# Moving the value products and the turned outputs between the halves of a head pair in a decoder layer

## The edit

In the pairs 2 to 13 the value product of the first half moves to the end of the second half, so that two stand there one after the other. The turned outputs `o0`, `o1`, `o2` and `o5` move from the second half of an even pair to the first half of the odd pair after it, ahead of the turned maxima; `o3` and `o4` stay where they were.

```diff
         for i in range(STEPS - 2):
-            v_after_t1[2 * i + 4] = f"o{i}"
+            if i in (NG - 1, NG):
+                v_after_t1[2 * i + 4] = f"o{i}"
+            else:
+                v_after_t0[2 * i + 5] = f"o{i}"
         v_after_t1[LAST - 1] = f"o{STEPS - 2}"
...
                 if r + 1 < LAST:
                     turn_negmax(r + 1)
-                if 2 <= r < LAST - 2:
-                    values(r // 2 - 1, 2 * (r % 2))
                 if r == LAST - 1:
                     values(STEPS - 2, 1)
                 scores_t(r, 1)
...
                 if 2 <= r < LAST - 2:
-                    values(r // 2 - 1, 2 * (r % 2) + 1)
+                    for k in range(2):
+                        values(r // 2 - 1, 2 * (r % 2) + k)
                 if r == LAST - 2:
                     values(STEPS - 2, 0)
```

## The computation

```python
# x: (2, 256, 128), context: (2, 512, 128), H = 16 heads of 16
x = layernorm(x + self_attention(x))
q, k, v = heads(x @ wq.T + bq), heads(ctx @ wk.T + bk), heads(ctx @ wv.T + bv)
s = where(mask == 0, -1e9, q @ k.T / 4)          # (2, 16, 256, 512)
x = layernorm(x + merge(softmax(s) @ v) @ wo.T + bo)
x = layernorm(x + experts(x))                    # 8 experts, top 2, and a shared one
```

## Where the time went without the edit

| | before |
|---|---|
| measured, median of 3 | 158.09 us (158.04 to 158.65) |
| the profiled execution, its time and its span | 157.97 us, 156.1 us |
| PE busy (TensorE matmuls) | 141.9 us (91%) |
| DVE busy (VectorE) | 120.3 us (77%) |
| ACT busy (ScalarE) | 107.2 us (69%) |
| POOL busy (GpSimd) | 53.0 us (34%) |
| value products, L838 | 256 matmuls, 19.2 us |
| row maxima, L1177 | 64, 41.5 us, 688 ns each |
| exponentials, L600 | 64, 34.8 us, 600 ns each |
| granted TensorE clock from 30 to 95 us | 1.00 |

### Profiler output for the unedited kernel

The page is one execution under the profiler, slowest core; times in us unless marked ns, Lnnn a source line. Parts: engine busy times, 40 slices in busy tenths (PEclk is TensorE's granted clock), DMA queues, the critical chain, the costliest instruction groups (busy, mean ns, idle before and its releaser), DMA issues.

```text
span 156.1 us, 3470 instructions
## 1 busy us (share of the span) xinstructions
PE 141.9 (91%) x1147; PEld 88.8 (57%) x1148; DVE 120.3 (77%) x339; ACT 107.2 (69%) x215; POOL 53.0 (34%) x95
## 2 busy tenths in 40 slices
PE   6997999988989999999988988999999899999760
PEld 5455676443423333333423358898888688899630
DVE  5888786999587888887897274789972998794982
ACT  3135779468595888687869778697798688968300
POOL 8077100115595795949594600201000000000201
PEclk9999999999999999999999999999999999999975
DMA  5960433750205233424240000520004300000011
GB/s 154 305 242 0 201 99 127 192 144 0 71 2 134 52 100 123 140 68 132 74 134 4 0 0 8 196 75 0 4 0 153 118 0 4 0 0 2 2 34 34
DMA packets 7203, 12.21 MB, mean 78 GB/s; under 512 B 825, under 2 KB 2962, under 8 KB 7186
## 3 DMA queue, kind: packets, MB, share of 16 engines
q1 hardware_dynamic: 7042, 11.93, 25.3%
q10 hardware_dynamic: 144, 0.07, 0.1%
HBM read 10.93 MB, written 1.06 MB: 77 GB/s over the span
## 4 chain that ended last, share of the span: by engine, by line
PE 51%; DVE 14%; issue 13%; POOL 9%; ACT 6%; DMA 5%; POOLq 1%; DVEq 0%; ACTq 0%
PE bank L949 13%; PE bank L973 12%; DVE region_j L1177 5%; PE bank L838 5%; PE bank L711 3%; PE bank L820 3%; PE bank L826 3%; PE bank L800 2%; POOL split L418 2%; PE bank L682 2%; DMA region_p<-weights 2%; PE bank L702 2%; DMA region_x<-x_t_w 2%; POOL qx L427 2%; PE bank L695 2%
## 5 line engine op out<-in xcount | busy, mean ns | idle before, releaser
L1177 DVE CUSTOM_DVE_ANT_0 region_j<-bank,mbias 128x512 bf16<-128x512 f32 x64 | 41.5, 688 | 9.7 <-PE bank L800 9.0
L600 ACT ACTIVATE region_p<-bank 128x512 f32<-128x512 f32 x64 | 34.8, 600 | 13.9 <-PE bank L826 13.6
L973 PE MATMUL bank<-h_parts,split 128*128 128x256 f32 (+1 forms) x156 | 32.0, 328 | 1.6 <-DVE h_parts L1332 1.6
L949 PE MATMUL bank<-x_parts,split 128*128 128x256 f32 (+1 forms) x156 | 31.6, 329 | 0.0
L973 PEld LDWEIGHTS bank<-h_parts,split 128*128 128x128 f32 x156 | 23.9, 189 | 5.2 <-DVE h_parts L1332 2.6
L949 PEld LDWEIGHTS bank<-x_parts,split 128*128 128x128 f32 x156 | 23.6, 189 | 3.1 <-issue 0.4
L402 POOL TENSOR_TENSOR rstd<-vare,row 128x2 f32<-128x2 f32 x6 | 4.7, 781 | 60.7 <-DVE vare L1123 60.7
L418 POOL TENSOR_TENSOR split<-raw,split 128x512 fp32r<-128x512 f32 x18 | 22.9, 1275 | 0.3 <-ACT split L503 0.2
L838 PE MATMUL bank<-region_p,vx 128*16 128x256 f32 x256 | 19.2, 384 | 0.0
L520 ACT ACTIVATE region_m<-bank,col 128x256 f32<-128x256 f32 (+1 forms) x26 | 13.6, 553 | 6.5 <-PE bank L949 6.5
L1332 DVE TENSOR_TENSOR h_parts<-region_p,h_parts 128x512 fp32r<-128x512 f32 x18 | 12.4, 689 | 4.5 <-ACT h_parts L530 4.1
(11 more groups left out here) (156 smaller groups left out, 211.3 us busy)
## 6 DMA issues: line engine op xcount, KB each, us to landing
raw<-w SPq DMA_DIRECT2D x18, 256.0 KB, 2.7
region_p<-weights SPq DMA_DIRECT2D x8, 256.0 KB, 3.7
heads<-region_p SPq DMA_DIRECT2D x1, 768.0 KB, 3.2
kx<-heads SPq DMA_DIRECT2D x12, 64.0 KB
region_p<-ctx_w SPq DMA_DIRECT2D x1, 640.0 KB, 5.6
kx<-heads SPq DMA_DIRECT2D x12, 48.0 KB
region_m<-mask SPq DMA_DIRECT2D x1, 512.0 KB, 7.0
region_x<-x_t_w SPq DMA_DIRECT2D x1, 320.0 KB, 2.9
```

The lines of the kernel that those rows point to most:

```text
L600: act.activation(pt[:, (2 * r + s) % (2 * GH), 512 * j:512 * j + 512], a_bank(("T", r, j, s))[:, :], ACT.Exp, scale=HEAD_SCALE).then_inc(a ...
L949: mm = pe.matmul(bank[s % 4][:, cols], lhs[2 * o][:, w], rhs[:, b:b + n, :].rearrange("p b n -> p (b n)"), start=(k == 0), stop=(k == 2))
L973: mm = pe.matmul(down_bank(g)[:, 0:width], lhs[2 * o + 1][:, (hc + i) * P:(hc + i + 1) * P], rhs[:, s % SLOTS, i * width:(i + 1) * width], ...
L1177: dve.tensor_tensor_reduce(junk[:, n % 4, :], v_bank(("S", r, q, s))[:, :], mbias[:, q, :], 1.0, LOWEST, ALU.add, ALU.max, rowmax[:, 2 * b ...
```

## On the chip

Run time stayed within half a per cent, up by 0.5%.

The kernel after takes 159.16 us (median of 20 runs, 158.59 to 161.59) against 158.79 us for the kernel before in the same runs (157.63 to 161.16). The ratio is 1.005, with a 95% interval of 1.0028 to 1.0073: slower by a little. The ratio is worked out without the disturbed runs; the medians are over all of them and lie closer, 0.37 us apart, which would be a ratio of 1.0023.

A forecast was written before the change was run, and what follows sets the result against it. One turn per head pair in the cross-attention, 3.70 us, was taken to set the pace. Gains of 1.4 us against 1.2 us for longer turns, plus a little at pair 10, left 0.2 us off: 157.9 us, range 156.7 to 159.3.

The forecast's parts named there:

- pair 10: Last pair with the longer turn, keeping an output at its end: adds a little, partly hidden by pairs 11 to 13.
- the new turn: Pairs 4 to 10: second scores wait for both first maxima, 1.84 us; a turn of about 3.9 us against 3.70.
- the price of the new turn: Pairs 4 to 10: 0.2 us more for each of six pairs, 1.2 us.
- the credits: Value product leaving the turn: 0.56 us at pair 2, also at pair 4, about 0.4 near pair 13; counted 1.4.
- The prediction's own rival: Cross-attention pairs: single gains hidden, longer turn whole, pair 10 paid fully, 159.3 us; slower by over 0.5% had chance 0.25.
- GpSimd's weight splitting: In the rival case, GpSimd work that, with ScalarE's exponentials, hides the single gains; no size of its own.

## Review

### Why the prediction missed

The forecast was 157.9 us, a hair faster than 158.09 and most likely no change; measured were 159.16 us against 158.79, a ratio of 1.005 (1.0028 to 1.0073).

**The main cause.** The old pace of a pair was set by a loop from VectorE's row maxima through GpSimd back to TensorE, with one value product in it. Taking the product out did not make a pair's turn shorter, because another loop, through VectorE's ring of three PSUM banks, is as long and took over. In it the row-side scores of a pair's second half (the second scores) wait until VectorE has taken both row maxima of the first half's scores, with an extra tile between them, and both products then stand in line behind those scores. The turn went from 3.72 us (22.35 for six) to 3.75 (22.50). That took the gain away. The net loss of 0.29 us in the section of the pairs, from the first transposed scores to the first expert product (61.28 us against 60.99), then comes from pair 10, whose ring holds turned queries and a turned output at once. With that pair's output moved into the next pair too, the section took 60.96 us, as before the change.

**Right: what the new turn is.** The prediction named the loop and read its wait off the old trace, at the step from an even pair to the odd one after it, where an output stands between two scores as well: 1.84 us from scores to scores. After, it is 1.84 us again (65.12 to 66.96 us), now inside every pair from 4 to 10. The test: with the first maxima taken over half the keys, the six turns fell from 22.50 to 20.63 us in the new order and stayed at 22.35 in the old one, and the kernels took 0.979 and 1.001 of the time before. The Trainium skill, in Perfetto Trace Analysis, section Optimization Strategy, says that the same gap repeating on the engine that should be saturated can mean that there is not enough SBUF or PSUM for the next tile, by the number of buffers or the size of the tiles. The trace agrees that the gap repeats, with 0.39 us on TensorE's weight load at 63.21, 66.96 and 70.71 us, all let go by a row maximum. No run gave the ring a fourth bank.

**Wrong in size: the price of the new turn.** It was summed to 3.9 us, 0.2 us more per pair and 1.2 us over six. It measured 3.75, and the six turns cost 0.15 us. The sum took two single products as 1.12 us; sixteen matmuls in a row moved the chain on by 0.99, as they already did once in the old trace, at 88.93 us.

**Wrong, and the step that failed: the credits.** The prediction counted 1.4 us for single places where the product had been in the way: 0.56 at pair 2, 0.56 more at pair 4, 0.4 near pair 13 (these add up to 1.5). At its second scores the kernel after leads by 0.30 us at pair 2, by 0.00 at pair 3 and by 0.30 at pair 4, with one product still to run each time, so there is one credit of 0.30 us at most; at pair 13 there is none (0.35 us behind). A product taken out of a wait on one engine is only worth what the next wait leaves. At pair 2 the second transposed scores did begin 0.55 us earlier, but a row maximum on VectorE held the second scores behind them back by 0.25 us, and at pair 3 the second transposed scores, without the product ahead of them, came too early for ScalarE's exponentials and waited 0.34 us. From 42 to 92 us TensorE's waits for GpSimd (1.3 us, six times) were gone, and waits for the exponentials came instead (1.6 us, seven times, against 0.6 before). The two products at the end of a pair also push the next pair's first transposed scores, and with them those exponentials, back: at pair 3 they began 12.95 us into the section against 12.80.

**Wrong: pair 10.** The prediction saw that this pair keeps a second tile, and let the later pairs hide part of it. They did not: the way from pair 10 to pair 11 cost 0.37 us against the old order, and at pair 13 the kernel was 0.35 us behind. With the products moved and all outputs left in place, every second pair looks like this one, 4.37 us long, and the section took 62.21 us.

**The prediction's own rival** said that other engines hide the single gains, that pair 10 pays fully and that the longer turn stays whole, which gave 159.3 us. The first two came true, the gains going to VectorE and the exponentials; GpSimd's weight splitting, which it also named, is not in the new chain of the pairs. The third cost 0.15 us and not 1.2. That 159.3 lies so near the measured 159.16 is luck: it was counted from 158.09, and in the runs with the new kernel the old one measured 158.79.

**Left open.** The pairs explain 0.29 us, a ratio of 1.002, just below the measured interval of 1.0028 to 1.0073. A second set of runs of the same code gave 1.0065 (1.0016 to 1.0113) with the pairs again at 61.28 us; the medians differ by 0.37 and 0.25 us, near the 0.29. The experts' part took 59.88 us against 59.99, and what comes behind it 6.17 against 6.26, so the rest is not there. The part ahead of the pairs, which the change does not touch, ended between 28.86 and 31.86 us in the eight profiles, in no order of old and new. Ratios also move without a cause in the pairs: with the outputs moved and the products left alone the pairs took 0.05 us less and the ratio was 0.9957 (0.9913 to 1.0001), and with the shorter maxima in the old order they took 0.63 us less and it was 1.0006 (0.9969 to 1.0042). That the rest of the 0.5% is such spread is likely, and not shown.

### What to carry to other kernels

Before you count what leaves the critical loop, write down the second longest loop over the same engines, with its buffer waits, in the new order: the gain ends where that one takes over. When engines take tiles from one ring in order, look for the iteration with the most tiles and cost it by itself, for nothing later need hide it. Where totals scatter more than the effect, compare a section between two instructions that the change does not touch: here it repeated to 0.01 us, while twenty runs of the new kernel ranged from 158.59 to 161.59 us.

### What the runs showed that I had not expected

- The section of the pairs took 61.28 us in both executions of the same code, while the start ahead of it varied by 3 us over the eight profiles. One part of that is the bias rows: they came 5.21 to 6.61 us after their issue in the five profiles whose chain they are on. Another is the clock of TensorE: in the two profiles with starts of 30.61 and 31.86 us it was granted at 0.50, the lower of its two levels (1.2 GHz), from 16 to 19 us and from 17 to 20 us, and at 1.00 in the others; between 14 and 16 us TensorE had been busy for 1.51 and 0.87 us of the two. How much of each start is due to which was not tested.
- With half the keys a row maximum took 0.42 us instead of 0.69, and two of them started 0.35 us apart instead of 0.61 (63.29 to 63.64 us, and 61.43 to 62.04). This brought the whole kernel 2% only in the new order, which then became faster than the old one: the new order is bound by VectorE's first maxima, and the old one is not.
